# Second attention of a two-layer block: row sums as sixteen extra columns of the value blocks

## The edit

In the second layer the value blocks are 16 of 32 columns: for each, 16 columns hold the values of two heads under their mask, and the other 16 hold the mask itself, filled once per buffer (`fill_ones`) ahead of the first values. One product then gives values and row sums next to each other in the 32 rows of its column group. There are 8 blocks for the main chunks and 8 for the rest. The first layer keeps its 24 products. GpSimd's two multiplications per sample write the new layout; the rest mask is expanded once in the setup. The division, the reciprocal and the residual read the values and the sums from their new places.

```diff
-        vbd = sb("vbd", [P, 2, (CM + RG) * 32])
+        vbd = sb("vbd", [P, 2, 2 * CM * 32])
...
+            def joined_heads(u):
+
+                return tmp[:, u, :].rearrange("p (b s h d) -> p b s h d", b=CM, s=2, h=2)[:, :, 0]
+
+            def joined_sums(u):
+                return tmp[:, u, :].rearrange("p (b s h d) -> p b s h d", b=CM, s=2, h=2)[:, :, 1, :, 0]
...
+            def value_blocks(u):
+
+                blocks = vbd[:, u, :].rearrange("p (r e c w) -> p r e c w", r=2, e=2, w=32)
+                return blocks[:, 0].rearrange("p e c w -> p (e c) w"), blocks[:, 1]
+
+            def fill_ones(pool):
+
+                for u in range(2):
+                    main, rest = value_blocks(u)
+                    pool.tensor_copy(main[:, :, 2 * DH:], main_mask[:].unsqueeze(1).to_broadcast([P, CM, 2 * DH])
+                                     ).then_inc(ones_ready, 1)
+                    pool.tensor_copy(rest[:, :, :, 2 * DH:],
+                                     rest_wide[:].rearrange("p (c h) d -> p c (h d)", c=4).unsqueeze(1).to_broadcast(
+                                         [P, 2, 4, 2 * DH])).then_inc(ones_ready, 1)
+
+            def build_joined(pool, g, u):
+                v = tile_vc[:, g, u, :, layer, :]
+                main, rest = value_blocks(u)
+                pool.tensor_tensor(
+                    main[:, :, 0:2 * DH], v[:, 0, :].rearrange("p (c w) -> p c w", w=2 * DH),
+                    main_mask[:].unsqueeze(1).to_broadcast([P, CM, 2 * DH]), ALU.mult).then_inc(vbd_ready, 1)
+                pool.tensor_tensor(
+                    rest[:, :, :, 0:2 * DH], v[:, 1, :].rearrange("p (e c w) -> p e c w", e=2, w=2 * DH),
+                    rest_wide[:].rearrange("p (c h) d -> p c (h d)", c=4).unsqueeze(1).to_broadcast(
+                        [P, 2, 4, 2 * DH]), ALU.mult).then_inc(vbd_ready, 1)
+
             def build_values(pool, g, u):
+                if layer == 1:
+                    build_joined(pool, g, u)
+                    return
...
-                            heads = tmp[:, 1 - u, 0:D].rearrange("p (h d) -> p h d", h=H)
-                            pool.tensor_tensor(heads, heads, rc[:, 1 - u, :].unsqueeze(2).to_broadcast([P, H, DH]),
-                                               ALU.mult).then_inc(out_scaled, 1)
+                            heads = joined_heads(1 - u)
+                            pool.tensor_tensor(
+                                heads, heads, rc[:, 1 - u, :].rearrange("p (b h) -> p b h", h=2).unsqueeze(3).to_broadcast(
+                                    [P, CM, 2, DH]), ALU.mult).then_inc(out_scaled, 1)
                             pool.wait_ge(out_scaled, t - 2)
-                        pool.tensor_tensor(xt, xt, tmp[:, 1 - u, 0:D], ALU.add).then_inc(res_done, 1)
+                            xj = xt.rearrange("p (j a w) -> p a j w", j=RG, a=2)
+                            heads = heads.rearrange("p (a j) h d -> p a j (h d)", a=2)
+                            pool.tensor_tensor(xj, xj, heads, ALU.add).then_inc(res_done, 1)
+                        if layer == 0:
+                            pool.tensor_tensor(xt, xt, tmp[:, 1 - u, 0:D], ALU.add).then_inc(res_done, 1)
...
+                def weigh_joined(u, n):
+
+                    for a in range(2) if n == REST else (n - EVEN,):
+                        for j in range(RG):
+                            left = vbd[:, u, 32 * (2 * j + a) + (CM * 32 if n == REST else 0):][:, 0:32]
+                            k = 8 + j // 2 if n == REST else 4 * a + j
+                            mm = pe.matmul(os_ps[32 * j:32 * j + 32, P * a:P * a + P], left, pT[:, P * k:P * k + P],
+                                           start=(n == REST and a == 0), stop=(n != REST), skip_group_check=True)
+                    return mm
+
                 def weigh(u, n):
+                    if layer == 1:
+                        return weigh_joined(u, n)
...
+                        if layer == 1:
+                            pe.wait_ge(ones_ready, 4)
                         for n in range(3):
                             pe.wait_ge(pT_ready, 3 * (t - 1) + n + 1)
                             mm = weigh(1 - u, n)
...
-                        dve.reciprocal(rc[:, v, :], tmp[:, v, D:2 * D].rearrange("p (h d) -> p h d", d=DH)[:, :, 0]
+                        dve.reciprocal(rc[:, v, :].rearrange("p (b h) -> p b h", h=2), joined_sums(v)
                                        ).then_inc(recip_ready, 1)
...
+                    pool.tensor_copy(rest_wide[:], rest_mask[:].unsqueeze(2).to_broadcast([P, 8, DH]))
...
                 pool.wait_ge(att0["pv_done"], B)
+                att1["fill_ones"](pool)
                 att1["build_first_values"](pool)
```

More of the change, by code:

```diff
@@ L71, in flamingo_kernel @@
         rest_mask = sb("rest_mask", [P, 8])
+        rest_wide = sb("rest_wide", [P, 8, DH])
         ones_bd = sb("ones_bd", [P, 4, 32])
@@ L164, in attention @@
             oT_ready = s_("oT_ready")
+            ones_ready = s_("ones_ready") if layer == 1 else None
             out_done = s_("out_done")
@@ L494, in vector @@
                 slots(dve, body, lambda t: after(dve, t))
-            return dict(build_first_keys=build_first_keys, build_first_values=build_first_values,
+            return dict(fill_ones=fill_ones, build_first_keys=build_first_keys, build_first_values=build_first_values,
                                    normalise=normalise, gpsimd=gpsimd, tensor=tensor, scalar=scalar, vector=vector,
```

## The computation

```python
def _L1_xattn_ref(x, y, pad_mask, Wq, Wkv):
    q = (x @ Wq.T).reshape(B, N, H, d).transpose(0, 2, 1, 3)
    kv = (y @ Wkv.T).reshape(B, N2, 2, H, d).transpose(2, 0, 3, 1, 4)
    k, v = (kv[0], kv[1])
    attn = jnp.einsum('bhnd,bhmd->bhnm', q * scale, k)
    attn = jnp.where(pad_mask[:, None, :, None], attn, jnp.float32(-1000000000.0))
    attn = jax.nn.softmax(attn, axis=-1)
    out = jnp.einsum('bhnm,bhmd->bhnd', attn, v)
    return out.transpose(0, 2, 1, 3).reshape(B, N, C)
...
x = x + jnp.tanh(g_xattn[1]) * _L1_xattn_ref(_layernorm(x, axis=-1), ctx_768, mask_BxS_bk0, L1_xattn_Wq, L1_xattn_Wkv)
```

## The kernel as it stood

| | |
|---|---|
| time, three runs | 334.25, 336.63, 339.27 us (median 336.63) |
| profiled execution: span | 332.9 us |
| PE busy | 298.6 us (90%) |
| DVE busy | 232.5 us (70%) |
| POOL busy | 199.5 us (60%) |
| ACT busy | 152.5 us (46%) |
| PE products of `weigh`, both layers, with `vbd` / with `ones_bd` | 768 / 768 instructions |

### One profiled run, no edit

How to read it: one execution, slowest core, us unless ns; L and a number is a source line. 1 busy time by engine, 2 the same in 40 slices (tenths; PEclk the granted TensorE clock), 3 DMA queues, 4 the chain that set the end, 5 groups by cost and what they waited for, 6 DMA issues and landing times.

```text
span 332.9 us, 9161 instructions
## 1 busy us (share of the span) xinstructions
PE 298.6 (90%) x3124; PEld 227.8 (68%) x3124; DVE 232.5 (70%) x715; ACT 152.5 (46%) x422; POOL 199.5 (60%) x355
## 2 busy tenths in 40 slices
PE   3999898999999998998899999989999999998674
PEld 3676576767777777876687877756776767766553
DVE  0563788998898897668454546879859687684484
ACT  3633354535324322264455555554654555644431
POOL 8308854642595784577300027778778898995381
PEclk9999999999999999599999999999999999999999
DMA  4790599000000011212223334311000110000013
GB/s 116 198 306 14 222 419 415 16 2 2 3 26 16 26 33 52 64 54 74 61 80 83 91 87 135 91 47 34 19 18 18 27 26 2 3 2 3 0 32 95
DMA packets 27193, 25.06 MB, mean 75 GB/s; under 512 B 5316, under 2 KB 25485, under 8 KB 26637
## 3 DMA queue, kind: packets, MB, share of 16 engines
q1 hardware_dynamic: 25101, 20.28, 18.9%
q0 software_dynamic: 2048, 4.20, 4.3%
HBM read 9.92 MB, written 14.55 MB: 74 GB/s over the span
## 4 chain that ended last, share of the span: by engine, by line
PE 56%; DVE 15%; ACT 7%; POOL 6%; issue 5%; DMA 1%; SPq 0%; DVEq 0%; ACTq 0%; POOLq 0%
PE bank L305 10%; PE scores_ps L322 7%; PE scores_ps L1468 6%; PE bank L293 5%; DVE mx L446 4%; PE bank L1450 3%; DVE pr L486 3%; PE bank L1451 2%; PE bank L1452 2%; ACT pT L394 2%; PE bank L122 2%; PE bank L283 2%; PE bank L1459 2%; PE bank L287 2%; POOL back L1553 2%
## 5 line engine op out<-in xcount | busy, mean ns | idle before, releaser
L394 ACT ACTIVATE pT<-bank 128x512 f32<-128x512 f32 (+1 forms) x96 | 47.2, 531 | 48.3 <-PE bank L293 48.3
L1553 POOL DMA_INDIRECT back<-expert_rows,row_of x32 | 31.2, 976 | 44.7 <-DMA expert_rows<-w_sb 36.1
L446 DVE TENSOR_REDUCE mx<-scores_ps 128x8 f32<-128x616 f32 x64 | 47.8, 788 | 5.7 <-PE scores_ps L322 5.6
L486 DVE TENSOR_TENSOR pr<-scores_ps,mx 128x512 f32<-128x512 f32 (+1 forms) x96 | 49.6, 573 | 0.6
L293 PE MATMUL bank<-ident,pr 128*128 128x128 f32 x320 | 45.7, 275 | 0.2 <-DVE pr L486 0.2
L293 PEld LDWEIGHTS bank<-ident,pr 128*128 128x128 f32 x320 | 36.1, 141 | 7.3 <-issue 6.7
L305 PE MATMUL bank<-pT,ones_bd 128*32 128x128 f32 x768 | 39.0, 273 | 1.0 <-issue 1.0
L305 PE MATMUL bank<-pT,vbd 128*32 128x128 f32 x768 | 39.3, 277 | 0.0
L931 POOL DMA_INDIRECT expert_rows<-xrn,row_of x32 | 31.8, 993 | 8.5 <-issue 7.1
L1502 DVE TENSOR_TENSOR w_sb<-w_sb,bank 128x256 f32<-128x256 f32 x39 | 16.3, 419 | 25.6 <-ACT w_sb L1481 25.5
L322 PE MATMUL scores_ps<-kbd,work 32*128 32x308 f32 x256 | 31.0, 469 | 2.7 <-DVE pr L486 2.5
(11 more groups left out here) (244 smaller groups left out, 654.9 us busy)
## 6 DMA issues: line engine op xcount, KB each, us to landing
expert_rows<-back SPq DMA_DIRECT2D x4, 2048.0 KB, 14.2
w_sb<-expert_rows SPq DMA_DIRECT2D x39, 64.0 KB, 1.8
expert_rows<-w_sb SPq DMA_DIRECT2D x39, 64.0 KB
w_sb<-in_L_ffn_w_dram SPq DMA_DIRECT2D x4, 512.0 KB, 5.5
xs<-in_x_dram SPq DMA_DIRECT2D x4, 256.0 KB, 4.1
w_sb<-in_L_ffn_w_dram SPq DMA_DIRECT2D x4, 256.0 KB, 6.6
out_dram<-xs SPq DMA_DIRECT2D x3, 256.0 KB, 2.3
expert_rows<-xrn,row_of POOLq DMA_INDIRECT x32, 2.2
```

The costliest lines, as they stand in the source:

```text
L394: act.activation(pT[:, lo:lo + P * len(chunks)], ps[:, 0:P * len(chunks)], ACT.Exp, scale=SCALE).then_inc(pT_ready, 1)
L446: dve.tensor_reduce(max_parts(v)[1 + half], sc[:, RG // 2 * half:RG // 2 * half + RG // 2], AX.X, ALU.max).then_inc(max_ready, 1)
L486: dve.tensor_tensor(part, ps, m.unsqueeze(3).to_broadcast(list(part.shape)), ALU.subtract).then_inc(shifted, 1)
L1553: pool.indirect_dma_start(back[:, b, k, :], None, xrow, bass.IndirectOffsetOnAxis(ap=row_of[:, b, k:k + 1], axis=0)).then_inc(gathered[b % ...
```

## Expected

It took TensorE's products to bound the second attention, with GpSimd's queue close behind: 2.7 us from GpSimd's waits and 0.5 to 1 us from later slots, about 3.3 us, giving 333.3 us, range 329.5 to 337.0.

## On the chip

The edit saved 0.55% of the run time.

The changed kernel takes 334.83 us (median of 20 runs, 333.48 to 335.59) against 336.48 us (median of 20 runs, 334.25 to 339.27) for the kernel before: a ratio of 0.9945, 95% interval 0.9926 to 0.9963. That is a gain of 1.65 us, about half of the 3.3 us that were forecast.

What follows compares the result with a forecast made beforehand.

Steps and rivals of the forecast that it cites:

- The chain of waits, said to stay on TensorE with short pieces of ScalarE: In the second attention, the chain of waits stays on TensorE and ScalarE; the products are its largest piece, 1.45 us a slot.
- The products, said to take 0.97 instead of 1.45 us: TensorE's products in each second-attention slot: 32 of 48 instructions remain, saving 0.48 us a slot, at most 7.7 us over 16.
- GpSimd close behind, so that at most a part arrives: GpSimd, busy 17.8 of 20 us between 285 and 305 us, keeps its in-order work, so not all 7.7 us arrives.
- GpSimd can be early by all its waits, 1.04 + 1.48 + 0.20 = 2.7 us: By 290.28 us GpSimd, and TensorE with it, gains no more than GpSimd's waits between 234 and 290 us, 2.7 us.
- The forecast's list: GpSimd's waits for other engines between 234 and 290 us in the second attention: 1.04, 1.48 and 0.20 us.
- Another 0.5 to 1 us from the slots behind: The second attention's slots behind about 290 us keep perhaps 0.5 to 1 us more; the channel mixing moves up too.
- the danger named in the forecast: Strided layouts cost GpSimd 0.15 us on each of four instructions per sample, 9.6 us: 343 us; slower by over 2% 0.04.
- off the path, as forecast: The four fills of ones, each like a 0.41 to 0.46 us build, fall where GpSimd idles during the experts.

## Review

### Why the prediction was right in its direction and twice too large

What was measured: 334.83 us against 336.48 us, a ratio of 0.9945 (0.9926 to 0.9963). The forecast was 333.3 us, within a range of 329.5 to 337.0.

**The main cause.** The change makes TensorE's work 0.44 us shorter in each of 16 slots, 7.0 us, but then TensorE no longer sets the pace. From the first transpose of the second attention to the first of the channel mixing (the stretch), the chain of work that ended last was TensorE's for 58% and GpSimd's for 19% of the time with 24 products, and TensorE's for 18% and GpSimd's for 49% with 16. GpSimd, busy for 73.0 of 83.3 us and with nothing taken off it, holds the others up by the order of VectorE's program: GpSimd adds a sample's attention to its residual, VectorE's statistics of that sample wait for this (15.0 us in all), and VectorE's next maxima, the reciprocal that GpSimd itself needs and the subtraction that TensorE waits for (6.0 us in all, 1.7 us before) stand behind the statistics. So it is a loop between GpSimd and VectorE, though GpSimd waited for the reciprocal at one place only, 1.48 us, and was otherwise held by its own queue. Making both sides of it lighter brings the saving out. As the kernels stand, the stretch took 84.32 us with 24 and 83.26 us with 16 products, 1.1 us apart; with GpSimd's rebuilding of the value blocks left out (0.8 us a slot) it took 81.3 and 78.2 us, 3.1 us apart; and with VectorE's statistics moved back by one slot as well, 79.7 and 73.6 us, 6.1 us apart of 7.0. The times of the last pair were 331.74 and 326.68 us.

**The chain of waits, said to stay on TensorE with short pieces of ScalarE.** True of the part it was read from, 265 to 300 us of the kernel before, and not of the part ahead of it: from 234.46 to 246.2 and from 255.23 to 262.2 us the chain of the kernel before runs through GpSimd's queue without a break, each time from a value block that had waited for the products (1.04 and 0.20 us) to the residual that VectorE waits for. There cheaper products could give no more than these two waits. The 1.48 us wait for the reciprocal lies outside the chain.

**The products, said to take 0.97 instead of 1.45 us.** Almost: they take 1.01 us, so 0.44 and not 0.48 us is saved per slot. A group of 48 takes 1.45 us and one of 32 takes 1.01, so 16 instructions are worth 0.44 us, 27.5 ns each, and 0.13 us of each group does not shrink with their number. The Trainium skill ("TensorEngine Tiling (Array Packing)", section "Key Properties") says that different tiles can load and multiply in parallel. This trace agrees: four transposes of the probabilities, which use all 128 columns and also stream 128, take 0.44 us, 110 ns each, four times the 27.5 ns of a product with a 32-column block, where four column groups take turns.

**GpSimd close behind, so that at most a part arrives.** Right: with GpSimd's rebuilding of the value blocks left out, the changed kernel took 330.38 us, 4.5 us less than it does in full.

**GpSimd can be early by all its waits, 1.04 + 1.48 + 0.20 = 2.7 us.** This is the step that failed. The first and the last were waits for the products, and they went. The 1.48 us were a wait for VectorE's reciprocal, and after the change it is still 1.48 us long. VectorE was late because it had itself waited 3.66 us for GpSimd's residual (3.55 us before), so this wait is a piece of the loop, and no earlier product shortens it. Without it the step gives 1.2 us, and the stretch became 1.1 us shorter. The forecast's list also lacked a wait of 0.34 us at 279.77 us, for VectorE's aggregate of the statistics; it stayed too, at 0.34 us.

**Another 0.5 to 1 us from the slots behind.** Smaller: behind 290 us GpSimd had two more waits, 0.23 us for the products and 0.19 us for VectorE's reciprocal, and both went. The kernel's 1.65 us, with an interval of about 1.2 to 2.5 us, lie somewhat above the stretch's 1.1 us, which is one profiled execution of each; where the rest is stays open.

**The costs of the new layout.** The rest build of the value blocks grew from 0.43 to 0.49 us and the main build stayed at 0.46 us; the scaling and the residual stayed at 0.41 and 0.46 us, so the danger named in the forecast (0.15 us on each of the four) did not come. With eight products fewer in the old layout, and so without the new one, the kernel took 335.08 us, against 334.83 us with the new layout: a cost or gain of the layout is not seen, though within the two intervals one of about 1.5 us could hide. The four fills of ones took 0.28 us each at 159.7 to 160.6 us, and GpSimd idled 35.7 us behind them: off the path, as forecast.

**What the forecast left out.** It took the amount of work in GpSimd's queue and its waits as the only limit behind TensorE. The order of VectorE's program matters as well: moving its statistics of a finished sample one slot later, with nothing removed, took the changed kernel to 331.19 us (0.984 of the kernel before, 0.9776 to 0.9903), 3.6 us less than the 334.83 us of the changed kernel as it is.

The direction was reasoned rightly, and a saving cut short by GpSimd was too. The size was not: 1.5 of the 3.3 us forecast rested on a wait that did not move, and the range was wide enough to hold the result all the same.

### What to carry to other kernels

An engine's wait can be given up only if what ends it gets earlier by the change. Before adding up idle times as slack, follow each releaser one step further back: if the releaser had itself waited for the engine in question, the wait belongs to a loop, as the 1.48 us here, which stayed. Read the chain of waits over the whole stage that the change touches; here its last 35 us were TensorE's, and a part ahead of them was GpSimd's. And when engines run in program order, look for an instruction that is not urgent (here the statistics of a finished sample) standing ahead of one that is (the next maxima); moving it takes no work away and was worth 3.6 us in the changed kernel, twice the 1.65 us of removing a third of the products.

### What the runs showed of the hardware

TensorE's granted clock fell to its lower level (0.50, 1.2 GHz) in two profiled executions of kernels with fewer products. In the changed kernel with the later statistics it fell at about 275 us, behind five microseconds in which TensorE was busy for 2.98 us; 32 product instructions that lasted 1.01 us elsewhere took 1.87 us there. In the kernel with eight products fewer in the old layout it fell at about 253 us and was back at 256 us, two microseconds behind a wait of 1.54 us for VectorE's subtractions; there the 32 took 1.60 us. I had not expected a kernel that got faster to show it. In the same stretch of the changed kernel itself, with 75.1 of 83.3 us busy and waits of up to 1.34 us, the clock stayed at 1.00.
